# A fused embedding, selective-scan and feed-forward kernel: its schedule rebuilt, with step sizes and inputs saved to DRAM tile by tile

## The chip, the cores and the metric

The kernel runs on one core of one Trainium2 chip. The metric is the device time of one execution in microseconds (us), the median of three runs. Everything is fp32.

## What is computed

There are 64 batches of 324 tokens with 192 features: 196 image patches and 128 text tokens. For each batch, cut to what matters:

```python
h = concat(conv16x16(image) + conv_b + pos, where(match, emb[predicted_token], 0))   # 324 x 192
xn = layernorm(h)
xp, z = split(xn @ W_in)                       # 384 each
xp = silu(xp)
dt_r, Bm, Cm = split(xp @ W_x)                 # 48, 16, 16
dt = softplus(dt_r @ W_dt + b_dt)              # 384
state = exp(dt * A) * state + dt * xp * Bm     # over the 324 tokens, 384 x 16 states
y = (sum_n state * Cm + D * xp) * silu(z)
h = h + layernorm(xn + y @ W_out) * gamma + beta
out = h + gelu(layernorm(h) @ W0 + b0) @ W1 + b1
```

## The kernel before

**Steps and units.** The scan of a batch is cut into 16 units (`UNITS`), each of 128 partitions (32 inner channels by 4 states) and 3 x 324 = 972 elements. A "step" is the time of one batch's 16 units, and its slots are numbered j = 0 to 15. In the step of batch b the engines also work for other batches: for a = b + 1 (`ahead`: the projections that make its step sizes dt and inputs u), for f = b + 2 (`front`: the patch convolution, the first layernorm and a projection), and for c = b - 1 (`behind`: the output projection, second and third layernorm and the feed-forward part). The program writes out by hand, for every engine, in which slot each piece is issued; an engine works strictly through its own list, and semaphores join the lists. 60 of the 64 steps stand in a hardware loop of two steps.

**The loop of one unit j.** ScalarE (ACT) makes `dA` = exp(dt * A) into PSUM (`decay`, L606, three instructions); GpSimd (POOL) makes `dBx` (`drive`, L516); VectorE (DVE) scans in place (`scan`, L937) and multiplies by C (`weigh`, L947); TensorE (PE) sums over the states with a fold matrix (`sums`, L741, and the D * xp term, L740) into one of two PSUM banks. There are two state buffers, so `decay` of unit j + 2, the first thing that ACT does in slot j, waits for `weigh` of unit j. When all units of one 128-channel group are folded (after units 7, 11 and 15 for groups 0, 1 and 2), DVE multiplies the sum by silu(z) (`gate`, L954).

**The other work.** All other matmul results go through two PSUM banks (`work`, `WORK = 2`) in the fixed order of the list `ORDER`, the banks alternating: an item can only start on PE when the item two places before it was drained. The items: `X1`, `X0` (dt_r; B and C), `D0` to `D2` (dt before softplus), `Z0` to `Z2` (z), `M0` to `M2` (xp), `T`, `U` (transposes), `P0` (convolution), `O0`, `O1` (output projection), `F0` to `F5` and `G0`, `G1` (feed-forward). ACT drains all but P0, O and G, which DVE drains (`embed`, `mixed`, `output`). ACT needs another function table for SiLU, for Ln (in the softplus) and for GELU, and loads the exp table again after each.

**SP** (the DMA queue) writes dt and u of the next batch to DRAM (`dt_blocks`, `u_blocks`) and reads them back, each row copied to four partitions, in four chunks (`dt_rep`, `u_rep`), each into a place that the running batch has finished with.

## Time and profile before

| | |
|---|---|
| median of 3 runs | 4982.06 us (4980.31 to 4985.32) |
| the profiled execution | 4982.27 us, its span 4980.5 us |
| busy in the span | DVE 77%, POOL 75%, PE 74%, ACT 67%, PE weight loads 41% |
| TensorE clock granted | 0.836 of full speed, mean |
| DMA | 464.60 MB moved, mean 93 GB/s |

No engine is near full: each waits for the others in turn. So the chains of waits within one step count, and the busy shares only say how far they could be shortened. "Idle before" an instruction is the time its engine stood still ahead of it, and the arrow names who released it. The granted TensorE clock changes between two levels (0.5, which is 1.2 GHz, and 1.0, which is 2.4 GHz), so one matmul has two durations.

### The profile page before, as it was taken

What the parts mean: (1) busy time and instruction counts of PE and PEld (TensorE: products, weight loads), DVE (VectorE), ACT (ScalarE), POOL (GpSimd) and SP (SyncE); (2) the same over time, 40 slices, a digit from 0 to 9 for tenths busy, and PEclk for the clock granted to TensorE, in tenths of its full rate; (3) what the DMA queues carried; (4) which work ended last, traced back from release to release, by engine and by line L of the source; (5) the groups of instructions that cost most, each with busy time, mean ns of one, the idle gap of its engine ahead of it and who ended that gap; (6) DMA issues with size and microseconds to landing.
All of it is one profiled execution on the core that took longest, in us unless ns stands there. A gap on an engine that the chain in (4) does not pass through costs nothing.

```text
span 4980.5 us, 64070 instructions
## 1 busy us (share of the span) xinstructions
PE 3674.4 (74%) x16549; PEld 2041.0 (41%) x16549; DVE 3833.6 (77%) x3768; ACT 3331.6 (67%) x5957; POOL 3750.2 (75%) x2785
## 2 busy tenths in 40 slices
PE   3577777777777777777777777777777777777776
PEld 2243443443443443443443443443443443443433
DVE  5677877778778778777778777778777778778775
ACT  1567667667667677676677677677677677676673
POOL 3778778778777787787787787787787787787774
PEclk9788888888888888888888888888888888888887
DMA  2332232232232232332332332332332332322320
GB/s 55 112 105 85 99 105 84 97 107 83 95 112 77 97 115 74 100 115 72 101 112 74 103 107 77 105 106 79 105 105 79 105 102 82 105 93 91 100 86 25
DMA packets 194639, 464.60 MB, mean 93 GB/s; under 512 B 30357, under 2 KB 103892, under 8 KB 194608
## 3 DMA queue, kind: packets, MB, share of 16 engines
q1 hardware_dynamic: 189008, 463.57, 28.3%
q0 software_dynamic: 5600, 0.67, 0.1%
q8 instruction: 13, 0.21, 0.0%
q14 instruction: 18, 0.15, 0.0%
HBM read 388.14 MB, written 82.18 MB: 94 GB/s over the span
## 4 chain that ended last, share of the span: by engine, by line
PE 38%; ACT 22%; DVE 20%; issue 14%; POOL 3%; DMA 1%; DVEq 1%; SPq 0%; ACTq 0%; POOLq 0%
PE work L754 19%; DVE states L937 10%; ACT states L606 9%; PE y_ps L741 6%; PE work L817 5%; DVE big L947 4%; PE work L793 3%; ACT xn L613 3%; DVE stats L927 2%; PE y_ps L740 2%; PE work L762 2%; ACT L651 2%; ACT L684 2%; ACT L680 2%; ACT corr L679 1%
## 5 line engine op out<-in xcount | busy, mean ns | idle before, releaser
L516 POOL TENSOR_TENSOR big<-big,bcr 128x972 f32<-128x972 f32 x1024 | 2303.7, 2255 | 759.3 <-DVE states L937 574.0
L937 DVE TENSOR_TENSOR_SCAN states<-states,big 128x972 f32<-128x972 f32 x1024 | 2233.9, 2182 | 256.8 <-ACT states L606 256.8
L606 ACT ACTIVATE states<-big,A 128x324 f32<-128x324 f32 x3072 | 1471.0, 521 | 851.0 <-DVE big L947 849.4
L741 PE MATMUL y_ps<-big,fold 128*32 128x324 f32 x6144 | 1031.9, 527 | 326.1 <-DVE big L947 326.1
L947 DVE TENSOR_TENSOR big<-states,bcr 128x972 f32<-128x972 f32 x1024 | 1191.4, 1163 | 71.1 <-DVE states L937 7.3
L754 PE MATMUL work<-xT,w_in 96*128 96x324 f32 x1536 | 654.1, 586 | 213.5 <-ACT xz L622 132.3
L754 PEld LDWEIGHTS work<-xT,w_in 96*128 96x128 f32 x1536 | 376.6, 257 | 495.2 <-ACT xz L622 164.7
L741 PEld LDWEIGHTS y_ps<-big,fold 128*32 128x32 f32 x6144 | 222.1, 119 | 850.9 <-DVE big L947 481.5
L954 DVE TENSOR_TENSOR yz<-y_ps,xz 128x324 f32<-128x324 f32 x192 | 94.0, 490 | 549.7 <-PE y_ps L741 549.7
L762 PE MATMUL work<-ident,xn 98*96 98x98 f32 (+1 forms) x768 | 134.7, 330 | 454.0 <-ACT xn L613 454.0
L754 PE MATMUL work<-x2T,w 96*128 96x324 f32 x1536 | 459.4, 449 | 0.6 <-ACT x2T L641 0.6
L628 ACT ACTIVATE gT<-work,b 128x324 f32<-128x324 f32 x384 | 203.6, 530 | 334.7 <-PE work L754 328.2
L773 PE MATMUL work<-w,gT 128*128 128x192 f32 x2304 | 415.0, 335 | 11.5 <-ACT gT L697 11.5
L773 PEld LDWEIGHTS work<-w,gT 128*128 128x128 f32 x2304 | 377.6, 192 | 78.3 <-ACT gT L697 45.2
L754 PEld LDWEIGHTS work<-x2T,w 96*128 96x128 f32 x1536 | 287.1, 194 | 197.5 <-issue 91.5
L622 ACT ACTIVATE xz<-work 128x324 f32<-128x324 f32 x384 | 160.4, 434 | 267.9 <-PE work L754 267.8
L762 PEld LDWEIGHTS work<-ident,xn 98*96 98x96 f32 (+1 forms) x768 | 95.3, 162 | 547.1 <-issue 322.3
L817 PE MATMUL work<-convw,img 128*128 128x192 f32 x1536 | 272.4, 335 | 6.1 <-issue 6.0
L817 PEld LDWEIGHTS work<-convw,img 128*128 128x128 f32 x1536 | 253.6, 193 | 39.8 <-issue 39.8
L793 PE MATMUL work<-xz,w_dt_rows 128*48 128x324 f32 x384 | 166.6, 587 | 108.2 <-ACT xz L654 108.2
L773 PE MATMUL work<-w_out,yz 128*128 128x192 f32 x1152 | 207.9, 336 | 44.7 <-DVE yz L954 44.7
L927 DVE BATCH_NORM_STATS2 stats<-res 128x6 f32<-128x192 f32 x384 | 112.6, 349 | 152.6 <-POOL res L551 146.0
(123 smaller groups left out, 4336.2 us busy)
## 6 DMA issues: line engine op xcount, KB each, us to landing
big<-dt_blocks SPq DMA_DIRECT2D x256, 486.0 KB, 5.2
big<-u_blocks SPq DMA_DIRECT2D x256, 486.0 KB, 4.4
bcr<-bc_rows SPq DMA_DIRECT2D x128, 648.0 KB, 4.9
img<-img_dram SPq DMA_DIRECT2D x64, 588.0 KB, 7.1
u_blocks<-u SPq DMA_DIRECT2D x256, 121.5 KB, 3.8
dt_blocks<-dt SPq DMA_DIRECT2D x256, 121.1 KB, 2.4
out_dram<-obuf SPq DMA_DIRECT2D x64, 147.0 KB
out_dram<-obuf SPq DMA_DIRECT2D x64, 96.0 KB
```

The costliest lines, as they stand in the source:

```text
L516: nc.gpsimd.tensor_tensor(rows3(dBx[:, r, :]), rows3(u_rep[:, chunk, :]), bcr[:, b.par, 0, q, None, :].broadcast_to([P, ROWS, NTOK]), ALU. ...
L606: last = nc.scalar.activation(states[:, buf, t], dt_rep[:, chunk, t], ACT.Exp, scale=A[:, e, q:q + 1])
L628: nc.scalar.activation(gT[:, m, :], bank[:, 0:NTOK], ACT.Identity, bias=b0[:, m:m + 1])\
L741: last = nc.tensor.matmul(y[BLOCK * i:BLOCK * i + BLOCK, :], fold[:], prod[:, j % PRODS, r * NTOK:(r + 1) * NTOK], start=False, stop=(q == ...
L754: last = nc.tensor.matmul(bank[:, 0:NTOK], weights[:, k, n0:n0 + P], x[:, k, :], start=(k == 0), stop=(k == 1))
L762: last = nc.tensor.transpose(bank[0:CH, t0:t0 + n], x[0:n, t, k * CH:(k + 1) * CH], ident[0:n, 0:n])
L773: last = nc.tensor.matmul(bank[:, i * C:(i + 1) * C], x[:, k, t0:t0 + P], weights[:, k, :], start=(k == 0), stop=(k == n - 1))
L793: last = nc.tensor.matmul(bank[0:n, 0:NTOK], rows_of[:, k, :], xz[:, a.par, k, :], start=(k == 0), stop=(k == KD - 1))
L817: last = nc.tensor.matmul(bank[:, t * C:(t + 1) * C], img[:, f.par, t0:t0 + P], convw[:, k, :], start=(k == 0), stop=(k == KT - 1))
L927: nc.vector.bn_stats(stats[:, which, t, :], x[:, t, :]).then_inc(stat_done[which], 1)
L937: nc.vector.tensor_tensor_scan(states[:, buf, 0:UNIT], states[:, buf, 0:UNIT], dBx[:, j % DRIVES, :], 0.0, ALU.mult, ALU.add).then_inc(sca ...
L947: nc.vector.tensor_tensor(rows3(prod[:, r, :]), rows3(states[:, buf, 0:UNIT]), bcr[:, b.par, 1, q, None, :].broadcast_to([P, ROWS, NTOK]), ...
```

## The change

The program keeps its units, tiles and matmuls and moves pieces to other slots.

- **PE.** X1 and X0 go from slot 3 to slot 0, O from 0 to 1, D from 4 to 3, P0 from 11 to 4, Z from 0 to 7, T from 14 to 11, M from 15 to 12, and both G from 12 and 13 to 13. The bias b1 of the last projection is added by a one-row matmul in each G tile, instead of by a GpSimd addition. `ORDER` follows.
- **ACT.** The drains move along (Z to slot 7, T to 11, M to 12, the first layernorm to 8). The one SiLU of a step over all six tiles of a batch, in slot 2, becomes a burst in slot 14, with two SiLU instructions of half the size between two table loads: the xp of batch f and the z of batch a.
- **DVE.** The gates stand ahead of the scans of slots 9, 13 and 1, where they stood behind the scans of slots 8, 12 and 0. `embed` goes from slot 12 to 6, `mixed` from 1 to 2, and `output` from slot 14 to slot 0 of the step after.
- **POOL.** The small pieces move along; the bias addition is gone.
- **SP.** dt and u are written with three DMAs each, one for a 128-channel tile and with a semaphore of its own, where four were written over all tiles. A chunk is read as soon as the tiles that it needs have landed. The output is stored at the start of the step after.

First place: PE's list around D2, in the loop; `sums` is `y_ps<-big,fold`. Before, D2 (slot 4) is followed by the sums of units 4 and 5:

```order
L800 MATMUL work<-dt_rows,w_dt 128x324 [waits drained1]
L734 REGISTER_ALU
L741 MATMUL y_ps<-big,fold 32x324 [waits prod_done]
L740 MATMUL y_ps<-xz,d_diag 128x324 [waits y_read]
L741 MATMUL y_ps<-big,fold 32x324 x2
L734 REGISTER_ALU
L741 MATMUL y_ps<-big,fold 32x324 [waits prod_done]
```

Now, D2 (slot 3), the sums of unit 3, P0 and the sums of unit 4:

```order
L817 MATMUL work<-dt_rows,w_dt 128x324 [waits drained0]
L758 MATMUL y_ps<-big,fold 32x324 [waits prod_done]
L758 MATMUL y_ps<-big,fold 32x324 x2
L825 MATMUL work<-convw,img 128x192 [waits drained1,img_in1]
L825 MATMUL work<-convw,img 128x192 x11
L758 MATMUL y_ps<-big,fold 32x324 [waits prod_done]
L757 MATMUL y_ps<-xz,d_diag 128x324 [waits y_read]
```

The convolution now stands one unit's sums behind D2, which waits for ACT to drain D0 (`drained0`).

Second place: PE's list around Z. Before, in slot 0, Z2 (the sixth row) is followed by the sums of unit 0:

```order
L754 MATMUL work<-xT,w_in 128x324 [waits drained0]
L754 MATMUL work<-xT,w_in 128x324
L754 MATMUL work<-xT,w_in 128x324 [waits drained1]
L754 MATMUL work<-xT,w_in 128x324
L94 REGISTER_ALU
L754 MATMUL work<-xT,w_in 128x324 [waits drained0]
L754 MATMUL work<-xT,w_in 128x324
L734 REGISTER_ALU
L94 REGISTER_ALU [waits prod_done]
L740 MATMUL y_ps<-xz,d_diag 128x324 [waits y_read]
```

Now, in slot 7, with the sums of unit 7 and the transpose U behind it:

```order
L771 MATMUL work<-xT,w_in 128x324 [waits drained0]
L771 MATMUL work<-xT,w_in 128x324
L771 MATMUL work<-xT,w_in 128x324 [waits drained1]
L771 MATMUL work<-xT,w_in 128x324
L771 MATMUL work<-xT,w_in 128x324 [waits drained0]
L771 MATMUL work<-xT,w_in 128x324
L758 MATMUL y_ps<-big,fold 32x324 [waits prod_done]
L758 MATMUL y_ps<-big,fold 32x324 x2
L779 MATMUL work<-ident,xn 96x98 [waits drained1,xn2_done]
```

Z2 waits for the drain of Z0, and the sums of unit 7, which the gate ahead of scan 9 needs, stand behind Z2.

Third place: ACT's drains of Z. Before, in slot 1, with the decay of unit 4 and the SiLU behind them:

```order
L622 ACTIVATE xz<-work 128x324 [waits filled0]
L622 ACTIVATE xz<-work 128x324 [waits filled1]
L94 REGISTER_ALU
L622 ACTIVATE xz<-work 128x324 [waits filled0]
L601 REGISTER_ALU
L94 REGISTER_ALU [waits dt_in1]
L606 ACTIVATE states<-big,A 128x324 [waits prod_done]
L606 ACTIVATE states<-big,A 128x324 x2
L651 ACT_TABLE_LOAD
```

Now, from the decay of unit 8 and the softplus of slot 6 to the drains of Z in slot 7:

```order
L617 ACTIVATE states<-big,A 128x324 [waits prod_done]
L617 ACTIVATE states<-big,A 128x324 x2
L680 ACTIVATE corr<-th 128x972 [waits sp_act]
L681 ACT_TABLE_LOAD
L685 ACTIVATE dt<-th 128x972 [waits dt_saved2,u_done,dt_saved1,dt_saved0]
L686 ACT_TABLE_LOAD
L617 ACTIVATE states<-big,A 128x324 [waits prod_done]
L617 ACTIVATE states<-big,A 128x324 x2
L624 ACTIVATE xn<-res,shift,rstd 128x192 [waits shift_done2,rstd_done2]
L624 ACTIVATE xn<-res,shift,rstd 128x192 x2
L633 ACTIVATE xz<-work 128x324 [waits filled0,y_read]
L633 ACTIVATE xz<-work 128x324 [waits filled1]
```

The drain of Z0 (the row with `filled0,y_read`) stands behind the softplus with its two table loads, a decay and a layernorm.

The diff, cut to its core:

```diff
-ORDER = (["O0", "O1", "Z0", "Z1", "Z2", "X1", "X0", "D0", "D1", "D2", "U0", "U1"] + [f"F{m}" for m in range(6)]
-         + ["P0", "G0", "G1", "T0", "T1", "M0", "M1", "M2"])
+ORDER = (["X1", "X0", "O0", "O1", "D0", "D1", "D2", "P0", "Z0", "Z1", "Z2", "U0", "U1"] + [f"F{m}" for m in range(6)]
+         + ["T0", "T1", "M0", "M1", "M2", "G0", "G1"])
...
+
+                    for chunk in range(CHUNKS):
+                        wait_sp(dt_in[chunk], b.count(16, 16))
+                    wait_sp(dt_done, a.count(1, 1))
+                    for k in range(KD):
+                        sp.dma_start(blocks(dt_d, k, 1), dt[:, k, 1:NTOK]).then_inc(dt_saved[k], 16)
+                    for chunk in range(2):
+
+                        wait_sp(dt_saved[chunk], a.count(16, 16))
+                        wait_sp(dA_done, b.count(UNITS, QUADS * (chunk + 1)))
+                        sp.dma_start(dt_rep[:, chunk, :], all_states(dt_d, chunk)).then_inc(dt_in[chunk], 16)
+                    wait_sp(dt_saved[2], a.count(16, 16))
...
-                    if j == 1 and s.ahead:
-                        if s.behind:
-                            act.wait_ge(y_read, c.count(KD, KD))
-                        gates(a, "Z", KD)
-                    if j == 2 and s.ahead:
-                        nc.scalar.preload_act_table_set("silu_and_others")
-                        wait_drained(act, s, "Z1")
-                        wait_drained(act, s, "Z2")
-                        nc.scalar.activation(xz[:, a.par], xz[:, a.par], ACT.Silu).then_inc(silu_done, 1)
-                        nc.scalar.preload_act_table_set("exp_and_others")
...
+                    if j == 7 and s.ahead:
+                        if s.behind:
+                            act.wait_ge(y_read, c.count(KD, KD))
+                        gates(a, "Z", KD)
                     if j == 8 and s.behind:
                         turned("U", x2T)
+                    if j == 8 and s.front:
+                        wait(act, x_posted, s.batch.count(1, 1))
+                        normalise(f, 0, h[:, f.par], xn[:, f.par], xn_done)
...
+                    if j == 11 and s.front:
+                        turned("T", xT)
...
+                    if j == 12 and s.front:
                         if s.scan:
-                            act.wait_ge(fold_done, s.batch.count(UNITS, 3 * QUADS))
+                            act.wait_ge(fold_done, s.batch.count(UNITS, 2 * QUADS + 1))
                         gates(f, "M", 0)
+                    if j == 14 and (s.front or s.ahead):
+                        nc.scalar.preload_act_table_set("silu_and_others")
+                        for item in ("M1", "M2") if s.front else ("Z1", "Z2"):
+                            wait_drained(act, s, item)
+                        if s.front:
+                            nc.scalar.activation(xz[:, f.par, 0:KD], xz[:, f.par, 0:KD], ACT.Silu).then_inc(silu_done, 1)
+                        if s.ahead:
+                            nc.scalar.activation(xz[:, a.par, KD:2 * KD], xz[:, a.par, KD:2 * KD], ACT.Silu)\
+                                .then_inc(gate_done, 1)
+                        nc.scalar.preload_act_table_set("exp_and_others")
 
...
+                        if bias is not None:
+                            nc.tensor.matmul(bank[:, i * C:(i + 1) * C], ones_row[:], bias, start=True, stop=False)
                         for k in range(n):
-                            last = nc.tensor.matmul(bank[:, i * C:(i + 1) * C], x[:, k, t0:t0 + P],
-                                                    weights[:, k, :], start=(k == 0), stop=(k == n - 1))
+                            last = nc.tensor.matmul(bank[:, i * C:(i + 1) * C], x[:, k, t0:t0 + P], weights[:, k, :],
+                                                    start=(k == 0 and bias is None), stop=(k == n - 1))
...
+                    if j == 1 and s.behind:
+                        pe.wait_ge(y_read, c.count(KD, KD))
+                        to_tokens("O", yz, w_out, KD, 0)
+                        to_tokens("O", yz, w_out, KD, 1)
+                    if j == 3 and s.ahead:
                         wait_drained(pe, s, "X1")
...
+                    if j == 4 and s.front:
+                        pe.wait_ge(img_in[f.par], f.plus(2).pair_count(16))
+                        bank, full = begin(s, "P0")
...
+                    if j == 7 and s.ahead:
+                        project("Z", range(3), w_in, xT, KD)
...
-                    if j == 12 and s.behind:
-                        pe.wait_ge(gelu_done, c.count(1, 1))
-                        to_tokens("G", gT, w1, KH, 0)
-                    if j == 13 and s.behind:
-                        to_tokens("G", gT, w1, KH, 1)
-                    if j == 14 and s.front:
                         pe.wait_ge(xn_done, f.count(3, 3))
                         turn("T", xn[:, f.par])
-                    if j == 15 and s.front:
+                    if j == 12 and s.front:
                         wait_drained(pe, s, "T0")
                         wait_drained(pe, s, "T1")
                         project("M", range(3), w_in, xT)
+                    if j == 13 and s.behind:
+                        pe.wait_ge(gelu_done, c.count(1, 1))
+                        to_tokens("G", gT, w1, KH, 0, b1[0:1, :])
+                        to_tokens("G", gT, w1, KH, 1, b1[0:1, :])
 
             run(pe, step)
...
             def gate(b, k):
 
+                dve.wait_ge(gate_done, b.count(1, 1))
                 dve.wait_ge(fold_done, b.count(UNITS, (8, 12, 16)[k]))
                 nc.vector.tensor_tensor(yz[:, k, :], y_ps[:, y_bank(b, k), 0:NTOK], xz[:, b.par, KD + k, :], ALU.mult)\
                     .then_inc(y_read, 1)
...
-                    dve.wait_ge(out_stored[c.par], c.pair_count(32) + 1)
-                    dve.wait_ge(h2b_done, c.count(1, 1))
-                    sum_tokens("G", h_post[:, c.par], obuf[:, c.par])
+                    dve.wait_ge(out_stored[e.par], e.pair_count(32) + 1)
+                    sum_tokens((2, 1), res, obuf[:, e.par])
...
+                    if j == 1 and s.behind:
+                        gate(c, 2)
+                    if j == 9 and s.scan:
+                        gate(s.batch, 0)
+                    if j == 13 and s.scan:
+                        gate(s.batch, 1)
                     if s.scan:
                         scan(s.batch, j)
-                    if j == 0 and s.behind:
-                        gate(c, 2)
-                    if j == 1 and s.behind:
+                    if j == 0 and s.out:
+                        output()
+                    if j == 2 and s.behind:
                         mixed()
                     if j == 5 and s.behind:
                         second()
-                    if j == 8 and s.scan:
-                        gate(s.batch, 0)
-                    if j == 12 and s.scan:
-                        gate(s.batch, 1)
-                    if j == 12 and s.front:
+                    if j == 6 and s.front:
                         embed()
-                    if j == 14 and s.behind:
-                        output()
                     if s.scan:
                         weigh(s.batch, j)
```

## Rows read from the trace of the kernel before

**Rows 1.** The page's head: span, busy time of each engine.

```profile
span 4980.5 us, 64070 instructions
...
PE 3674.4 (74%) x16549; PEld 2041.0 (41%) x16549; DVE 3833.6 (77%) x3768; ACT 3331.6 (67%) x5957; POOL 3750.2 (75%) x2785
```

**Rows 2.** The page's part 4: the chain that ended last, by engine.

```profile
PE 38%; ACT 22%; DVE 20%; issue 14%; POOL 3%; DMA 1%; DVEq 1%; SPq 0%; ACTq 0%; POOLq 0%
```

**Rows 3.** Timeline of DVE: start us, us, instruction, [idle before <- releaser].

```profile
272.92 0.50 DVE L954 TENSOR_TENSOR yz<-y_ps,xz 128x324 f32<-128x324 f32 x1 [5.53 <-PE y_ps L741]
...
4778.99 0.49 DVE L954 TENSOR_TENSOR yz<-y_ps,xz 128x324 f32<-128x324 f32 x1 [5.53 <-PE y_ps L741]
```

**Rows 4.** Groups of DVE from 2470.23 to 2545.59: busy, mean ns | idle before.

```profile
L937 DVE TENSOR_TENSOR_SCAN states<-states,big 128x972 f32<-128x972 f32 x16 | 34.9, 2181 | 4.0 <-ACT states L606 4.0
L947 DVE TENSOR_TENSOR big<-states,bcr 128x972 f32<-128x972 f32 x16 | 18.6, 1164 | 1.2 <-DVE states L937 0.2
L927 DVE BATCH_NORM_STATS2 stats<-res 128x6 f32<-128x192 f32 x6 | 1.8, 350 | 2.3 <-POOL res L551 2.2
L954 DVE TENSOR_TENSOR yz<-y_ps,xz 128x324 f32<-128x324 f32 x3 | 1.5, 490 | 9.0 <-PE y_ps L741 9.0
```

**Rows 5.** Timeline of DVE around two waits of one step.

```profile
2493.67 0.88 DVE L927 BATCH_NORM_STATS2 stats<-res 128x6 f32<-128x192 f32 x3 [2.24 <-POOL res L551]
...
2526.76 0.55 DVE L963 TENSOR_TENSOR h<-work,pos 128x384 f32<-128x384 f32 x1
...
2528.56 1.14 DVE L947 TENSOR_TENSOR big<-states,bcr 128x972 f32<-128x972 f32 x1
```

**Rows 6.** Timeline of ACT, slots 2 to 7 of one step.

```profile
2483.34 1.28 ACT L651 ACT_TABLE_LOAD   x1
...
2487.77 1.44 ACT L606 ACTIVATE states<-big,A 128x324 f32<-128x324 f32 x3
...
2499.43 1.45 ACT L606 ACTIVATE states<-big,A 128x324 f32<-128x324 f32 x3
2500.82 1.00 ACT L679 ACTIVATE corr<-th 128x972 f32<-128x972 f32 x1
...
2505.45 1.44 ACT L606 ACTIVATE states<-big,A 128x324 f32<-128x324 f32 x3
2506.84 1.41 ACT L613 ACTIVATE xn<-res,shift,rstd 128x192 f32<-128x192 f32 x3
```

**Rows 7.** Timeline of PE in the same step.

```profile
2478.98 2.53 PE L754 MATMUL work<-xT,w_in 96*128 96x324 f32 x4 [2.13 <-ACT xz L622]
...
2486.51 1.84 PE L793 MATMUL work<-xz,w_dt_rows 128*48 128x324 f32 x6 [0.69 <-ACT xz L654]
...
2502.82 1.30 PE L741 MATMUL y_ps<-big,fold 128*32 128x324 f32 x6 [2.07 <-DVE big L947]
2508.37 1.31 PE L762 MATMUL work<-ident,xn 98*96 98x98 f32 x6 [4.25 <-ACT xn L613]
...
2513.17 3.54 PE L754 MATMUL work<-x2T,w 96*128 96x324 f32 x12
2516.63 0.75 PE L741 MATMUL y_ps<-big,fold 128*32 128x324 f32 x6
...
2521.45 4.17 PE L817 MATMUL work<-convw,img 128*128 128x192 f32 x24
...
2526.23 4.17 PE L773 MATMUL work<-w,gT 128*128 128x192 f32 x24
...
2546.22 3.19 PE L773 MATMUL work<-w_out,yz 128*128 128x192 f32 x18 [0.69 <-DVE yz L954]
```

**Rows 8.** Stretches of 4 us: busy us of PE, PEld, DVE, ACT, POOL; PEclk; DMA.

```profile
2480.00:2484.00 4.00, 4.00 (x14) 1.61 (x16) 3.77 (x4) 2.44 (x5) 3.10 (x6) 0.50 0.00 0
...
2512.00:2516.00 4.00, 4.00 (x14) 2.19 (x14) 3.79 (x4) 0.88 (x2) 3.83 (x3) 0.90 0.47 105
```

**Rows 9.** Who waited for whom: us in total, times, longest.

```profile
POOL big L516 <- DMA big<-u_blocks: 133.2, 46, 12.5
```

More of the change, by code:

```diff
@@ L75, with __init__ @@
 class Step:
-    def __init__(self, batch, first, front=True, ahead=True, scan=True, behind=True):
+    def __init__(self, batch, first, front=True, ahead=True, scan=True, behind=True, out=True):
         self.batch, self.front, self.ahead, self.scan, self.behind = batch, front, ahead, scan, behind
+        self.out = out
         kinds = (FRONT if front else {}) | (AHEAD if ahead else {}) | (BEHIND if behind else {})
@@ L377, in step @@
             def step(s, load=True):
-                f, a, b, c = s.batch.plus(2), s.batch.plus(1), s.batch, s.batch.plus(-1)
+                f, a, b, c, e = (s.batch.plus(k) for k in (2, 1, 0, -1, -2))
+                if s.out:
+                    for item in (2, 1):
+                        bank, uses = s.work(item)
+                        wait_sp(drained[bank], uses + 1)
+                    sp.dma_start(out_d[e.index(), 0:NPATCH, :].rearrange("(t p) c -> p t c", p=TP),
+                                 obuf[0:TP, e.par, 0:2, :]).then_inc(out_stored[e.par], 16)
+                    sp.dma_start(out_d[e.index(), NPATCH:NTOK, :], obuf[:, e.par, 2, :])\
+                      .then_inc(out_stored[e.par], 16)
                 if s.ahead:
@@ L445, in _ @@
             step(POST)
+            step(OUT)
             for q in range(2):
@@ L680, in step @@
                         nc.scalar.preload_act_table_set("natural_log")
-                        wait(act, dt_saved, a.count(64, 0))
+                        for k in range(KD):
+                            wait(act, dt_saved[k], a.count(16, 0))
                         wait(act, u_done, a.count(1, 0))
@@ L781, in step @@
                         sums(s.batch, j - 1)
-                    if j == 0 and s.behind:
-                        pe.wait_ge(y_read, c.count(KD, KD))
-                        to_tokens("O", yz, w_out, KD, 0)
-                        to_tokens("O", yz, w_out, KD, 1)
                     if j == 0 and s.ahead:
-                        project("Z", range(3), w_in, xT, KD)
-                    if j == 3 and s.ahead:
                         pe.wait_ge(silu_done, a.count(1, 1))
@@ L957, in step @@
             def step(s):
-                f, c = s.batch.plus(2), s.batch.plus(-1)
+                f, c, e = s.batch.plus(2), s.batch.plus(-1), s.batch.plus(-2)
                 def embed():
-                    wait(dve, posted, s.batch.count(2, 2))
+                    wait(dve, h_posted, s.batch.count(1, 1))
                     bank = wait_filled(dve, s, "P0")
```

179 lines of the change are left out of this document (80 added, 99 removed).

## The prediction

> **What bounds the kernel now.** The page's head comes first: the busiest engine, DVE, works 77% of the span, POOL 75%, PE 74% and ACT 67% [rows 1]. So a step is longer than any engine's work, and the chain that ended last confirms it: PE 38%, ACT 22%, DVE 20% and 14% of issue take turns on it [rows 2]. Next comes the length of a step. The same gate (group 1) starts at 272.92 in the second step and at 4778.99 sixty steps later [rows 3], so a step takes 4506.07 / 60 = 75.10 us. The groups of DVE in one step (2470.23 to 2545.59, 75.36 us) say what DVE waits for: 9.0 us for PE's sums ahead of the gates, 4.0 for ACT's decay, 2.2 for POOL [rows 4]. That is 15.2 us, and without it a step of DVE's own work and its small gaps is 75.36 - 15.2 = 60.2 us. I count in this form: a step is 60.2 plus DVE's waits. One slot is a scan of 2.18 and a weigh of 1.16 [rows 4], with the gaps 3.37; work that DVE does behind a scan starts 2.1 after the scan's start.
>
> **The durations.** On ACT a decay takes 1.39 from its start to the next start, the softplus part of slot 6 takes 2505.45 - 2500.82 = 4.63 with its two table loads, a SiLU burst 2487.77 - 2483.34 = 4.43, a layernorm about 1.35, one drain of 324 columns 0.45 [rows 6]. PE has two speeds. The sums of a unit took 1.30 in one place and 0.75 in another; two matmuls of 324 columns take 1.1 fast (F, six in 3.54) and about 2.3 slow (Z2) [rows 7], in a stretch whose clock was 0.50, that is 1.2 GHz [rows 8]. The slow places stand behind idle time: 2.1, 2.07 and 4.25 us [rows 7]. After the restart at 2508.37 the clock had risen at about 2512.8 (0.90 over 2512 to 2516 [rows 8]), 4.4 us later; I take 4.7. The convolution's 24 records take 0.171 each fast [rows 7] and by the ratio of sums about 0.29 slow.
>
> **What the change removes.** The waits of the gates as they are now, 9.0 us, since a gate stands a slot later and P0 and M no longer stand ahead of the sums it needs; and the waits of the two tail scans on ACT. If nothing took their place, the step would be about 62. But PE's and ACT's lists make new chains; each is followed here against DVE's natural time.
>
> *Second layernorm (slots 3 to 5).* From decay 5 through ACT's layernorm and two POOL instructions to DVE's statistics it is 2493.67 - 2487.77 = 5.9 [rows 5, 6]; DVE gets there after 3.37 + 2.1 = 5.47. **Wait 0.45.**
>
> *P0 to embed (slots 4 to 6).* D2 waits for ACT to drain D0, behind decay 6: 1.39 and two passes of 0.45, 2.3 after the slot starts. PE has stood idle since D1, some 7 us, so it restarts slow: D2 1.1, sums 1.3, then P0: 2.3 us slow (8 records) and 16 x 0.171 = 2.8 fast. P0 is full at 2.3 + 2.4 + 5.1 = 9.8. DVE wants it after a slot, 1.0 and 0.45 of the second layernorm and 2.1, at 6.9. **Wait 2.9.** It was hidden before by the later place of `embed`. The embedding itself takes 2528.56 - 2526.76 = 1.8 as before [rows 5].
>
> *Z to gate 0 (slots 6 to 9).* This is the largest. From the start of decay 8: 1.39, softplus 4.63, decay 9 1.39, layernorm 1.35, drain of Z0 0.45: 9.2. Only then can Z2 start; PE has finished Z1 at about 3 and idled 6 us, so Z2 takes 2.3 and the sums of unit 7 1.3: 12.8. DVE stands ready at the gate after two slots, 6.7. **Wait 6.0.** Queued behind the gate: scan 9 and, through `y_read`, the sums of unit 8.
>
> *F to scan 14.* From the gate on: decay 11 starts at 3.8, F0 to F5 with ACT's drains end at 11.2 (three items take 3.5 [rows 7], and PE waits once for a drain), decay 13 at 12.5, T's drains 13.25, the GELU burst (as the SiLU's) 17.65, decay 14 19.05. Scan 14 is due at 0.4 + 4 x 3.37 + 3.37 + 0.4 = 17.7. **Wait 1.4.**
>
> *M to scan 15.* M2 waits for the drain of M0 behind decay 14, at 19.5, after 4.4 us of idle PE: slow, 2.2. Its drain and decay 15 end at 23.5; scan 15 is due at 22.5. **Wait 1.0.** The next step's first scan then starts at 26.9.
>
> *G to output and gate 2.* From 21.7: sums 1.3 slow, then G0 and G1 with the bias: 36 records and 6 more for three bias matmuls (the 192 columns that every record of G0's 4.17 has [rows 7]; 1.0 us new). Four of 42 slow: G1 is full at 30.65, 3.8 into the step, where `output` wants it at 2.1. The sums of units 13, 14 and 15 stand behind G (2.05), so gate 2 goes at 5.85, not at 3.9. **Wait 1.95** for both.
>
> *X and O to mixed.* X1 and X0 take 3.4 (the first 1.84 [rows 7]), sums 1.2, O 3.2 [rows 7]: full at 13.75, against 11.7 for the first half. **Wait 1.45.** The SiLU burst of slot 14 ends 2.6 into the step with decay 1 behind it at 4.0; scan 1 starts at 6.25, so it costs nothing. The Trainium skill's "ScalarE: Activation LUTs" (What ACT_TABLE_LOAD costs) has each switch at a load of 1.28 us and a drain of 1.38, 2.66 in all. The loads here are 1.28 and the rows show no drain behind them (table, SiLU, table in 4.43). By the page the burst would end 2.7 later, decay 1 at 6.7, and the step would be some 0.4 longer, about 5017 for the kernel.
>
> Sum of the waits: 0.45 + 2.9 + 6.0 + 1.4 + 1.0 + 1.95 + 1.45 = 15.15, so a step takes 60.2 + 15.2 = 75.4, against 75.1. Sixty steps: **+18**.
>
> **What costs nothing.** POOL loses an addition and its work is 3750.2 / 64 = 58.6 us a step [rows 1], under DVE's 60.2; its drives run up to three units ahead, so only a delay of some 9 us in one place would reach a scan. SP's writes (six instead of eight, the first chunk read before the last tile has landed) bring the chunks of the next batch earlier. POOL waited for u 133.2 us in 46 times [rows 9], but ahead of a drive that DVE needs three units later. Were that cover gone, it would cost up to those 133.2. In the prologue it gains 1 to 2 us.
>
> **The ends** (estimates from the waits above). Prologue: SiLU after three projections instead of six, of 1.1 to 1.2 each, -4. First step: the silu burst between decays 0 and 1, waits at embed and gate 0, +7. Second step, which had more waits than the others and now has no output, -7. Last two: no Z in the last, so no wait at gate 0, +1 and -5. In all -8, within 15 either way.
>
> The profiled run was 4982.27 with a span of 4980.5, 0.2 from the median of 4982.06, so I take +18 - 8 = +10 from the median: **4992**. That is no change that could be told: 0.2% (10 us) is about what a measurement of this kernel can tell from no change.
>
> **Rivals.**
>
> *PE warm (0.24).* PE is slow at three restarts in my sum. If the clock stayed at its upper level there, P0 is full 1.95 sooner, gate 0 goes 1.8 sooner (Z2 1.2, sums 0.6), and the chain from M2 to mixed is 2.2 shorter: 5.95 a step, 357 in all, 4635. For it: X1, behind 0.69 us of idle time, ran fast (1.84 for six records). Against it: the idle times in my count are 7, 6 and 4.4 us, and behind 4.25 us PE was slow [rows 7]. Partly warm gives 4750 to 4930.
>
> *PE has room, and its waits go (0.08).* A list that is looser by a slot takes DVE's waits for PE away; left are 0.45, 0.7 (decay 9 behind the softplus) and 1.4: 62.7 a step, 60 x 12.4 = 744 less, about 4240. For it: the weight loads are busy 41% only [rows 1] and DVE is the fullest. Against it: the order of Z2, ahead of unit 7's sums. The Trainium skill's "Perfetto Trace Analysis" (Identifying the Most-Contended Engine) judges TensorE by its weight loads, not by matmul time, and by that rule PE has headroom and DVE is the one to relieve.
>
> *The clock returns late (0.20), slower.* After the restart at 2478.98 it was still 0.50 through 2480 to 2484 [rows 8] and came back about 6.5 us after it. With 6.5 instead of 4.7 at D2, Z2 and M2, P0 and G are 0.7 later each and the first F items 0.9: 2.3 a step, 5130. Partly: 5060. It decides, as slower by over 0.2%, once the three places cost 0.2 us a step more than I count.
>
> *My forecast (0.48)*, its own range 4930 to 5050, by gaps of 0.05 us at some twenty handovers in a step (+1 us a step at most) and 1 us of error in the two large waits.
>
> **Chances.** Of my forecast's 0.48, 0.13 lie below 4972, 0.12 within 4972 to 4992 and 0.23 above (the small handovers add, none takes away). The warm rival gives 0.23 to faster and, where it is nearly nothing, 0.01 to the same; the loose one 0.08 to faster; the late one 0.20 to slower. Faster: 0.13 + 0.23 + 0.08 = 0.44; same: 0.12 + 0.01 = 0.13; slower: 0.23 + 0.20 = 0.43. The range leaves out the 0.08 and the far ends of the other two: 4660 to 5110.
>
> **What would show it.** In the changed kernel: DVE's gate 0, ahead of scan 9, waits about 6 us for `y_ps` in every step, with Z2 and the sums in slow records ahead of it; `embed` waits about 3 us for P0; gates 1 and 2 wait 0 and some 0.5; `output` waits 1 to 2 us for G; the step is 75.4; table loads stay six a step; POOL's idle time grows. The forecast is wrong if gate 0 waits under 4 us, if the records of P0 are all at 0.17, or if scans wait for `dBx`, which would mean that POOL is late.

## The result

The changed kernel takes 5389.03 us (median of 4 runs, 5387.51 to 5390.08) against 4983.63 (4 runs beside it, 4980.31 to 4985.32): a ratio of 1.0814, 95% interval 1.0795 to 1.0833. It is 8% slower, where I had forecast 4992 us and a range up to 5110. (Two runs below have one execution far outside the others, 9106 us in the first filled run and 17449 us with the tiled writes; their medians count it, their ratios leave it out.)

The head of the profile after and its chain by engine, the lines that answer to [rows 1, 2]:

```profile
span 5386.4 us, 65008 instructions
...
PE 3983.8 (74%) x16933; PEld 2292.5 (43%) x16933; DVE 3871.3 (72%) x3768; ACT 3350.3 (62%) x6023; POOL 3668.5 (68%) x2722
...
PE 58%; ACT 18%; DVE 13%; issue 10%; POOL 0%; ACTq 0%; DMA 0%; DVEq 0%; SPq 0%; POOLq 0%
```

DVE's work is nearly what it was (3871 against 3834 us, 38 of the 406), so the rest of the 406 us are waits. PE has 309 us more busy time and its share of the chain rose from 38 to 58%. Who DVE waited for in the whole kernel: us in total, times, longest.

```profile
DVE yz L973 <- PE y_ps L758: 425.1, 126, 6.4
DVE h L982 <- PE work L825: 310.5, 64, 26.3
DVE obuf L991 <- PE work L792: 279.9, 125, 28.5
DVE states L955 <- ACT states L617: 217.0, 123, 2.4
DVE res L991 <- PE work L792: 94.5, 126, 2.4
```

The waits of one step, from DVE's timeline:

```profile
2489.22 2.19 DVE L955 TENSOR_TENSOR_SCAN states<-states,big 128x972 f32<-128x972 f32 x1 [2.27 <-ACT states L617]
2493.96 2.19 DVE L955 TENSOR_TENSOR_SCAN states<-states,big 128x972 f32<-128x972 f32 x1 [1.28 <-ACT states L617]
2501.50 0.56 DVE L991 TENSOR_TENSOR obuf<-work,res 128x384 f32<-128x384 f32 x1 [1.97 <-PE work L792]
2504.16 0.36 DVE L991 TENSOR_TENSOR obuf<-work,res 128x192 f32<-128x192 f32 x1 [2.11 <-PE work L792]
2506.02 0.49 DVE L973 TENSOR_TENSOR yz<-y_ps,xz 128x324 f32<-128x324 f32 x1 [0.42 <-PE y_ps L758]
2513.01 0.56 DVE L991 TENSOR_TENSOR res<-work,x_post 128x384 f32<-128x384 f32 x1 [1.03 <-PE work L792]
2513.99 0.36 DVE L991 TENSOR_TENSOR res<-work,x_post 128x192 f32<-128x192 f32 x1 [0.42 <-PE work L792]
2526.11 0.88 DVE L945 BATCH_NORM_STATS2 stats<-res 128x6 f32<-128x192 f32 x3 [0.47 <-POOL res L571]
2535.05 0.56 DVE L982 TENSOR_TENSOR h<-work,pos 128x384 f32<-128x384 f32 x1 [4.50 <-PE work L825]
2551.10 0.50 DVE L973 TENSOR_TENSOR yz<-y_ps,xz 128x324 f32<-128x324 f32 x1 [6.37 <-PE y_ps L758]
...
5008.70 0.50 DVE L973 TENSOR_TENSOR yz<-y_ps,xz 128x324 f32<-128x324 f32 x1 [6.36 <-PE y_ps L758]
```

Gate 0 starts at 2551.10 and, thirty steps later, at 5008.70: a step takes 81.92 us, against 75.10 [rows 3] and 75.4 forecast. Every wait stands where the forecast had it, and they sum to 20.84 us instead of 15.15 (60.2 + 20.8 = 81.0; of the last 0.9, 0.6 is DVE's busy time, which is 38 us longer over 64 steps, and the rest small gaps).

PE behind those waits, from M2 to the output, with the restart ahead of P0 one step later, and then stretches of 1 and 2 us (busy us of PE, PEld, DVE, ACT, POOL; PEclk; DMA share; GB/s):

```profile
2489.59 2.53 PE L771 MATMUL work<-xT,w_in 96*128 96x324 f32 x4 [3.80 <-ACT xz L633]
...
2493.28 1.00 PE L790 MATMUL work<-b,ones_row 1*128 1x192 f32 x2
2494.22 4.21 PE L792 MATMUL work<-w,gT 128*128 128x192 f32 x12
2498.36 0.95 PE L790 MATMUL work<-b,ones_row 1*128 1x192 f32 x2
2499.24 2.22 PE L792 MATMUL work<-w,gT 128*128 128x192 f32 x12
2501.39 0.59 PE L790 MATMUL work<-b,ones_row 1*128 1x192 f32 x2
...
2525.93 1.45 PE L817 MATMUL work<-dt_rows,w_dt 48*128 48x324 f32 x2 [7.05 <-ACT relu L671]
```

```profile
2444.00:2446.00 2.00, 1.96 (x8) 0.69 (x8) 1.68 (x7) 1.31 (x4) 2.00 (x2) 0.50 0.00 0
...
2450.00:2452.00 2.00, 2.00 (x10) 2.00 (x10) 0.00 (x0) 0.03 (x1) 1.86 (x3) 0.66 0.00 0
...
2470.00:2472.00 2.00, 2.00 (x7) 0.65 (x6) 1.90 (x2) 1.90 (x5) 2.00 (x2) 0.54 0.27 92
...
2499.00:2500.00 1.00, 1.00 (x7) 0.76 (x6) 0.52 (x1) 0.99 (x2) 0.23 (x1) 0.93 0.00 0
```

Twelve records of G took 4.21 us while slow and 2.22 fast: 0.35 us for a slow record of 192 columns, not my 0.29. The restart ahead of P0 (2525.93, in the step before at 2444.0) was followed by half the clock (0.50, that is 1.2 GHz) until about 2451.3, 7.3 us later, not 4.7. The restart at Z's last third (2465.3) had the clock back at 2471.8, 6.5 us later, the one at M2 (2489.59) at 2499.1, 9.5 later, in the second of G's three tiles. The three matmuls of the bias (two records each) took 1.00, 0.95 and 0.59 us, 2.5 a step and not 1.0.

### The profile page after: what moved, and what is told of

It is laid out like the page before. It is cut to its first block, busy times and chain, and to the rows that moved or that the text cites. A ratio compares the mean times of both kernels' runs of the same rounds, so it can differ in the third digit from the quotient of the medians.

```text
span 5386.4 us, 65008 instructions
## 1 busy us (share of the span) xinstructions
PE 3983.8 (74%) x16933; PEld 2292.5 (43%) x16933; DVE 3871.3 (72%) x3768; ACT 3350.3 (62%) x6023; POOL 3668.5 (68%) x2722
## 4 chain that ended last, share of the span: by engine, by line
PE 58%; ACT 18%; DVE 13%; issue 10%; POOL 0%; ACTq 0%; DMA 0%; DVEq 0%; SPq 0%; POOLq 0%
PE work L771 14%; PE work L792 14%; PE y_ps L758 10%; PE work L825 8%; DVE states L955 6%; ACT states L617 6%; PE work L806 4%; DVE big L965 3%; PE work L790 3%; PE y_ps L757 2%; DVE stats L945 2%; PE work L817 2%; ACT xn L624 2%; PE work L779 2%; ACT L705 2%
## 5 line engine op out<-in xcount | busy, mean ns | idle before, releaser
L771 PE MATMUL work<-xT,w_in 96*128 96x324 f32 x1536 | 638.7, 564 | 649.5 <-ACT xz L633 611.9
L758 PE MATMUL y_ps<-big,fold 128*32 128x324 f32 x6144 | 965.2, 517 | 191.2 <-DVE big L965 191.1
L771 PEld LDWEIGHTS work<-xT,w_in 96*128 96x128 f32 x1536 | 336.7, 236 | 903.6 <-ACT xz L633 676.3
L792 PE MATMUL work<-w,gT 128*128 128x192 f32 x2304 | 555.9, 405 | 0.0
L792 PEld LDWEIGHTS work<-w,gT 128*128 128x128 f32 x2304 | 485.7, 239 | 66.8 <-issue 66.8
L817 PE MATMUL work<-dt_rows,w_dt 48*128 48x324 f32 x384 | 179.9, 583 | 442.6 <-ACT relu L671 442.6
L825 PEld LDWEIGHTS work<-convw,img 128*128 128x128 f32 x1536 | 391.9, 280 | 71.0 <-issue 71.0
L825 PE MATMUL work<-convw,img 128*128 128x192 f32 x1536 | 410.8, 449 | 6.1 <-issue 6.0
L973 DVE TENSOR_TENSOR yz<-y_ps,xz 128x324 f32<-128x324 f32 x192 | 94.5, 492 | 425.2 <-PE y_ps L758 425.1
L817 PEld LDWEIGHTS work<-dt_rows,w_dt 48*128 48x128 f32 x384 | 74.9, 227 | 521.7 <-ACT relu L671 476.3
L991 DVE TENSOR_TENSOR obuf<-work,res 128x384 f32<-128x384 f32 (+1 forms) x128 | 58.5, 458 | 279.9 <-PE work L792 279.9
L982 DVE TENSOR_TENSOR h<-work,pos 128x384 f32<-128x384 f32 x64 | 35.7, 558 | 310.5 <-PE work L825 310.5
L508 POOL TENSOR_SCALAR veps<-mv 128x3 f32<-128x3 f32 x192 | 47.3, 247 | 248.8 <-DVE mv L948 243.3
```

Source lines behind the costliest of these rows:

```text
L758: last = nc.tensor.matmul(y[BLOCK * i:BLOCK * i + BLOCK, :], fold[:], prod[:, j % PRODS, r * NTOK:(r + 1) * NTOK], start=False, stop=(q == ...
L771: last = nc.tensor.matmul(bank[:, 0:NTOK], weights[:, k, n0:n0 + P], x[:, k, :], start=(k == 0), stop=(k == 1))
L792: last = nc.tensor.matmul(bank[:, i * C:(i + 1) * C], x[:, k, t0:t0 + P], weights[:, k, :], start=(k == 0 and bias is None), stop=(k == n ...
L817: nc.tensor.matmul(bank[:, 0:NTOK], w_dt[:, k * P:(k + 1) * P], dt_rows[:], start=True, stop=True).then_inc(full, 1)
L825: last = nc.tensor.matmul(bank[:, t * C:(t + 1) * C], img[:, f.par, t0:t0 + P], convw[:, k, :], start=(k == 0), stop=(k == KT - 1))
```

## The experiments

Theory at this point: P0, G and the bias are slower than I counted since the clock stays low longer. Rival: z, queued late, is the cause, and the rest follows. Each run of a group stood on one chip beside the kernel before (4982 to 4984 us in all of them).

**An early Z.**

```
-ORDER: "D0", "D1", "D2", "P0", "Z0", "Z1", "Z2"    (Z in slot 7 on PE and ACT)
+ORDER: "Z0", "Z1", "Z2", "D0", "D1", "D2", "P0"    (Z in slot 2)
```

> The changed kernel with Z (its three matmul pairs and ACT's drains) in slot 2 instead of slot 7, and nothing else moved. Theory A (order of the lists): gate 0 waits 6.4 us a step because the sums of unit 7 stand behind Z2, and Z2 behind an ACT drain; with Z away that wait is gone and only 0.7 us of scan 9 behind the softplus is left. Step 81.9 - 5.7 = 76.2, kernel about 5389 - 350 = 5040. Rival (PE has too much matmul time in a step, wherever it stands): the wait moves on and the time stays within 0.5% of 5389.

5175.9 us, ratio to before 1.0388 (1.037 to 1.0405), 213 below the changed kernel. The gates' waits fell from 425 to 81 us, but those for ACT's decay rose from 217 to 371 and those for POOL from 36 to 102. I had expected 350 us less. Of the 344 us that the gates gave back, 131 were lost again at other waits.

**Matmuls of zero weights where PE stood idle.** They add nothing to an open sum; their only effect is that PE is busy ahead of its next work. In the first run 11 stand ahead of D2, 9 ahead of Z2 and 6 ahead of M2; in the second only those ahead of D2.

```
+def keep(k, n, quads=0):
+    for _ in range(n):
+        nc.tensor.matmul(y[...], zeros[:], filler, start=False, stop=False)
...
+if k == 2 and s.scan:
+    keep(0, 11)
```

> The changed kernel with filler matmuls in three places where PE stands idle: 11 ahead of D2 (7.05 us idle), 9 ahead of Z2 (6.04 us), 6 ahead of M2 (3.8 us). A filler is a matmul of 324 columns with 32 zero weight columns, added to an open sum, so the output does not change. Theory B (clock): the three restarts are slow because PE stood idle; kept busy, PE stays at 2.4 GHz, P0 takes 4.2 instead of 6.5 us, Z2 and sums 1.9 instead of 3.7, G 7.5 instead of 10.8, and embed's wait falls by 3, gate 0's by 1.9, scan 15's by 1.1, output's by 2.8: 8.8 us a step, kernel about 4830. Rival (these matmuls are slow for another reason, such as operands fetched while DMA and GpSimd use the memory): the records stay at 0.34 us, and the fillers only delay D2, Z2 and M2: 5389 or up to 2% more.

> The changed kernel with the 11 fillers ahead of D2 alone. Theory B: P0 runs fast, embed waits 1.5 instead of 4.5 us; Z2 and M2 restart slow as before. 3 us a step less, kernel about 5210. Rival: no gain, or what is gained at embed is lost again at the gate that follows, since P0 only ends sooner and the chain behind it is ACT's: 5389.

4882.18 us (0.9797; 0.9777 to 0.9816) and 5179.31 us (1.0394; 1.0377 to 1.0411), 52 above and 31 below what I expected. More work for PE made the kernel 507 us faster. The granted clock rose from 0.791 to 0.953 over the span. The same records in the first run:

```profile
2445.85 4.17 PE L838 MATMUL work<-convw,img 128*128 128x192 f32 x24
...
2486.56 0.59 PE L801 MATMUL work<-b,ones_row 1*128 1x192 f32 x2
2487.08 2.22 PE L803 MATMUL work<-w,gT 128*128 128x192 f32 x12
2489.22 0.59 PE L801 MATMUL work<-b,ones_row 1*128 1x192 f32 x2
```

P0 is back at the 4.17 us of before [rows 7], G's first tile went from 4.21 to 2.22. So the low clock is what made them late. Not everything is the clock's: in the filled run the scan of slot 14 still waits 2.09 us (2.27 without the filling) and gate 0 still 4.63.

The second run fills only ahead of P0. DVE's waits for P0 and for the gates, and PE's wait ahead of the last third of Z and M, in the whole kernel:

```profile
DVE h L995 <- PE work L838: 132.9, 64, 26.1
DVE yz L986 <- PE y_ps L760: 424.9, 126, 6.4
PE work L782 <- ACT xz L635: 611.4, 125, 6.1
```

The embedding's wait fell from 310.5 to 132.9 us, and neither the gates' (425.1 before the edit) nor PE's idle time ahead of Z2 and M2 (611.9) moved. So P0's lateness is not what makes PE idle ahead of Z2: an earlier P0 is worth its own wait.

**The transfers.** The tiled writes added to the kernel before, and taken out of the changed one.

```
-for i in range(P // BLOCK):
-    sp.dma_start(blocks(u_d, 0)[i], u[BLOCK * i:BLOCK * i + BLOCK, :, :]).then_inc(u_saved, 16)
-wait_sp(u_saved, a.count(64, 64))
+for k in range(KD):
+    sp.dma_start(blocks(u_d, k, 0), u[:, k, :]).then_inc(u_saved[k], 16)
```

> The kernel before with the DMA part of the change alone: dt and u written by three DMAs, one per 128-channel tile, each with its own semaphore, and a chunk read once its tiles have landed. Theory: hidden behind drives that are ahead, 4983 within 0.2%. Rival: POOL's waits for u (133 us in all) were partly on the path and get shorter: up to 1% faster; or the strided writes land later: slower by about the same.

> The changed kernel with its transfers put back: the four DRAM writes of dt and of u over all tiles, one semaphore each, one wait ahead of the reads. Theory (the step decides; POOL and ACT are a chunk ahead and the gate and decay work of a slot does not wait for the first chunk): the same within 0.3% of 5389 us. Rival, from the run of the kernel before with tiled writes (ratio 1.0061): the transfers cost about 0.6% here too, so this run is near 5357 us, 32 us faster. A step of DVE of 81.9 us and the waits for PE (yz 425, h 310, obuf 280 us in all) must be seen unchanged by either.

5021.98 us with a wide scatter (4986.87 to 5036.62 in the eight executions of the ratio; 1.0061, 1.0037 to 1.0084), and 5385.52 us (1.0808; 1.079 to 1.0826). In the kernel before, the tiled writes cost 0.6% (0.4 to 0.8), where I had expected at most 0.2; why, these runs do not show. In the changed one, where DVE waits for PE anyway, they are hidden (3.5 us, less than the intervals are wide). POOL's wait for u shows it:

```profile
POOL big L524 <- DMA big<-u_blocks: 200.1, 64, 13.8
```

That is the kernel after with the old writes; with the tiled ones it is 359.9 us, against 133.2 [rows 9]. 160 us more of POOL's waiting reached nothing.

**The same filling in the kernel before.** 3, 4 and 4 zero-weight matmuls in slots 5 to 7, 2 ahead of U, 3 ahead of T and 1 ahead of M.

> The kernel before, with matmuls of zero weights added to open accumulation groups (values unchanged) in slots 5, 6, 7 (3, 4 and 4 of them), ahead of U (2), T (3) and M (1), some 17 of 0.17 us or 2.9 us a step. Theory (the granted clock falls after PE's idle stretches and this lengthens the chains DVE waits for, before as after): DVE's waits of 14.9 us a step shrink by 3 to 4.5 us, 63 steps x 4 = 250 us, so 4690 to 4790 us. Rival (the clock only harms the changed order; the fillers cost what they take on chains that DVE waits for): 4980 to 5100 us. If the theory holds, the changed order with fillers (4882) no longer beats the order before with them.

4817.04 us (0.9671; 0.9655 to 0.9687). Filling gives the kernel before 165 us (4982.45 beside it) and the changed one 507. With both filled, the changed order is still 65 us slower; the two have 17 and 26 zero-weight matmuls in a step and at different places, so this compares them only roughly.

**The bias.**

```
-to_tokens("G", gT, w1, KH, 0, b1[0:1, :])
+to_tokens("G", gT, w1, KH, 0)
```

> The changed kernel without the one-row matmuls that add b1 to the output (so its output lacks b1). Recorded in the forecast: 1.0 us a step for them, which gives 5389 - 64 = 5325 us. Read from the trace after: 1.00, 0.96 and 0.59 us, about 2.3 to 2.5 us a step on PE's chain ahead of the output's waits, which gives 5389 - 63 x 2.35 = 5240 us. If the output's waits (obuf 280 and res 94.5 us in all) fall and the first result after is unchanged, the one-row matmuls are hidden or the clock falls further instead.

> The changed kernel with b1 added by POOL again and no one-row matmuls (the output is whole, unlike in the run without the bias). If the 3.4 us a step of that run belong to the one-row matmuls and POOL has the 1 us to spare, it is the same: 5175 us, within 0.3%. Rival: POOL's extra operation and DVE's wait for it take some back: 5190 to 5240 us.

> The changed kernel with the zero-weight matmuls of the filled run (4882 us) and b1 added by POOL. What is left is the changed order with a clock that stays up and no one-row matmuls. If those cost only their own 1.6 us a step at full clock: 4882 - 100 = 4780 us, below the kernel before with such matmuls (4817). If they cost what they did without them (214 us): 4670 us. If they are hidden now, 4882 us.

5175.14 us (1.0387; 1.037 to 1.0405) without b1, 5174.51 (1.0383; 1.0369 to 1.0398) with POOL adding it as before, 4760.52 (0.9552; 0.9539 to 0.9566) with POOL's b1 and PE filled. The three one-row matmuls cost 214 us, 3.4 us a step; at full clock 122, 1.9 a step. Without b1, DVE's wait for the output, the restart at M2 in one step, and PE's clock behind it:

```profile
DVE obuf L991 <- PE work L792: 66.6, 63, 24.8
```

```profile
2475.12 2.53 PE L771 MATMUL work<-xT,w_in 96*128 96x324 f32 x4 [3.80 <-ACT xz L633]
```

```profile
2480.00:2484.00 4.00, 4.00 (x22) 4.00 (x21) 3.90 (x3) 3.97 (x5) 2.17 (x1) 0.84 0.33 124
```

The wait for the output fell from 279.9 to 66.6 us, which is all of the 214. Behind the same 3.80 us of idle time the clock was back at about 2481.3, 6.2 us after the restart and not 9.5. So the one-row matmuls cost their own time and another 3.3 us of half clock for G.

**The bias in the kernel before**, and its control, in which POOL's addition is a copy and no matmul is added:

```
-nc.gpsimd.tensor_tensor(h_post[:, c.par], res[:], b1[:, None, :].broadcast_to([P, 3, C]), ALU.add)
+nc.gpsimd.tensor_copy(h_post[:, c.par], res[:])
...
+nc.tensor.matmul(bank[:, i * C:(i + 1) * C], ones_row[:], bias, start=True, stop=False)   (first kernel only)
```

> The kernel before with b1 added by the one-row matmuls of the change, and POOL's addition turned into a copy: one part of the change alone. In the trace before, DVE's output addition waits for nothing in the steady step. If the one-row matmuls harm wherever they stand (3.4 us a step): 4983 + 214 = 5197 us. If they harm only because the changed order reads the output right behind PE: 4983 to 5020 us.

> The kernel before with POOL's addition of b1 turned into a copy and no one-row matmuls (its output lacks b1). The run of before with one-row matmuls was 41 us faster than before; POOL's operation fell from 1.40 to 0.66 us, 47 us over 63 steps. If POOL is the reason: 4940 us here too. If the one-row matmuls kept the clock up (0.860 against 0.836): 4983 us here, clock 0.836.

4943.2 us (0.9919; 0.9905 to 0.9934), and 4983.6 (0.9999; 0.9989 to 1.0009). The same three matmuls that cost 214 us in the changed kernel gain 41 in the kernel before. POOL's shorter operation is not the reason, since the control moved nothing. I had expected 4983 to 5020 or 5197, and no gain. What differs is the matmuls and the clock, 0.860 against 0.836, and DVE's waits at the gates, 492 against 550 us.

**All together, and the embedding.** The combined kernel has the early Z, POOL's b1, the embedding a slot later, and zero-weight matmuls (4 ahead of D2, 3, 4 and 4 in slots 5 to 7, 6 ahead of U and of M2); the bare one is the same without them. The edit of the late embedding:

```
-if j == 6 and s.front:     (DVE)
+if j == 7 and s.front:
     embed()
-if j == 7 and s.front:     (POOL)
+if j == 8 and s.front:
     norm(f, 0)
-if j == 8 and s.front:     (ACT, behind the first half of hidden() now)
+if j == 10 and s.front:
     normalise(f, 0, h[:, f.par], xn[:, f.par], xn_done)
```

> The changed kernel with five edits: Z back in slot 2 (as in the run with an early Z), zero-weight matmuls ahead of D's third tile (4), in slots 5 to 7 (3, 4, 4), ahead of U (6) and M's third tile (6), b1 added by POOL again instead of by one-row matmuls, and the embedding's P and h one slot later. If the causes (late z, low clock, one-row matmuls) are separate, DVE's waits of 20.8 us a step fall to 8 to 11: 68 to 71 us a step, 4450 to 4650 us. If they are one chain that only hands its delay on, as the run with an early Z showed for 213 of 350 us, 4700 to 4850 us. Above 4882 us the edits cancel each other.

> The combined kernel (4656 us) without its zero-weight matmuls: early Z, POOL's b1, the embedding a slot later. If clock and order add up, its time is that of the run with an early Z (5176) less the bias's 214: 4960 us, so 300 us of the combined gain are the clock's. If PE, which was busy 92% there, keeps the clock up by its own work in this order: 4700 to 4800 us. If the early Z and the late embedding only hand delays on: 5050 us or more.

> The changed kernel with the embedding a slot later: DVE's h (slot 7 instead of 6), POOL's first norm (slot 8) and ACT's normalisation (slot 10) follow; PE's P0 stays. If h's wait of 4.5 us a step only goes away: 5389 - 283 = 5106 us. If P0's end is hidden but the time comes back at gate 0 behind it (6.36 us now): 5389 us, within 0.5%. If removing it also keeps PE's clock up, as the combined kernel (4652) suggests: below 5050 us.

> The changed kernel with the early Z and POOL's b1, without the late embedding. If the two add up (213 and 214 us): 4962 us. If the early Z pays more once PE is less loaded: 4800 to 4900 us. If both take from the same wait: 5050 to 5170 us. The combined kernel (4652) minus this one is what the late embedding is worth there.

> The changed kernel with the late embedding and POOL's b1, Z at its place in slot 7. If the parts add up, it is the run of the late embedding alone less 214 us. Gate 0's wait for late z must stay (400 us in all or more); if it falls below 200 us, the late z was not its cause but P0 ahead of it on PE.

| kernel after, with | us | ratio to before (95%) | below 5389 |
|---|---|---|---|
| combined and filled | 4656.47 | 0.9343 (0.932 to 0.9365) | 733 |
| combined, bare | 4652.23 | 0.9336 (0.9322 to 0.9349) | 737 |
| late embedding alone | 4965.64 | 0.9967 (0.9954 to 0.9979) | 423 |
| early Z and POOL's b1 | 4898.31 | 0.9833 (0.9816 to 0.9849) | 491 |
| late embedding and POOL's b1 | 4720.43 | 0.9473 (0.9457 to 0.9489) | 669 |

My theory of separate causes fell here: early Z is worth 213 alone and 68 on top of the two others, and the late embedding, whose wait is 4.5 us a step, is worth 6.8. ACT, DVE and PE in the changed kernel, around gate 0:

```profile
2538.03 1.44 ACT L617 ACTIVATE states<-big,A 128x324 f32<-128x324 f32 x3 [6.11 <-DVE big L965]
2539.41 1.00 ACT L680 ACTIVATE corr<-th 128x972 f32<-128x972 f32 x1
2540.43 1.28 ACT L681 ACT_TABLE_LOAD   x1
2541.72 1.01 ACT L685 ACTIVATE dt<-th 128x972 f32<-128x972 f32 x1
2542.75 1.28 ACT L686 ACT_TABLE_LOAD   x1
2544.05 1.44 ACT L617 ACTIVATE states<-big,A 128x324 f32<-128x324 f32 x3
2545.43 1.41 ACT L624 ACTIVATE xn<-res,shift,rstd 128x192 f32<-128x192 f32 x3
2546.74 0.74 ACT L633 ACTIVATE xz<-work 128x324 f32<-128x324 f32 x2
```

```profile
2536.86 1.14 DVE L965 TENSOR_TENSOR big<-states,bcr 128x972 f32<-128x972 f32 x1
```

```profile
2538.72 2.45 PE L771 MATMUL work<-xT,w_in 96*128 96x324 f32 x8
2547.21 2.53 PE L771 MATMUL work<-xT,w_in 96*128 96x324 f32 x4 [6.04 <-ACT xz L633]
```

DVE is held 4.50 us at the embedding, and slot 6's weigh (2536.86) stands behind it. ACT's next decay waits 6.11 us for this weigh, and its softplus, next layernorm and Z's drains stand behind the decay. PE has run two thirds of Z at full speed and then idles 6.04 us for the first drain, restarts at half clock, and gate 0 waits 6.37. The same place with the embedding a slot later, ACT, PE and DVE:

```profile
2485.11 1.44 ACT L617 ACTIVATE states<-big,A 128x324 f32<-128x324 f32 x3
...
2493.96 0.74 ACT L633 ACTIVATE xz<-work 128x324 f32<-128x324 f32 x2
```

```profile
2494.43 1.36 PE L771 MATMUL work<-xT,w_in 96*128 96x324 f32 x4 [0.71 <-ACT xz L633]
```

```profile
2483.90 1.17 DVE L965 TENSOR_TENSOR big<-states,bcr 128x972 f32<-128x972 f32 x1
...
2488.21 0.56 DVE L982 TENSOR_TENSOR h<-work,pos 128x384 f32<-128x384 f32 x1 [1.04 <-PE work L825]
...
2496.59 0.50 DVE L973 TENSOR_TENSOR yz<-y_ps,xz 128x324 f32<-128x324 f32 x1 [1.99 <-PE y_ps L758]
```

ACT waits for nothing at the decay, PE idles 0.71 instead of 6.04 and keeps its clock (1.36 us for four records, not 2.53), and gate 0 waits 1.99. Where the 6.8 us come from is read between the restart of D2 and gate 0: 25.2 us before the edit (2525.93 to 2551.10) and 17.4 with it (2479.18 to 2496.59), 7.8 less, of which 1.0 comes back elsewhere in the step. Of the 7.8, 4.5 are the wait for P0, which no longer stands ahead of slot 6's weigh, 1.8 are the embedding itself (2535.05 to 2536.86), which DVE now does while ACT is at its softplus, and about 1.5 are Z2 and the sums behind it at full clock. The clock is the smallest part. P0 itself is no faster (6.39 us against 6.48); PE works at it while ACT runs, so it has no long gap ahead of Z2. Z is still in slot 7 here, and the gates' waits fell from 425 to 196 us all the same. The pieces of POOL and ACT that the edit moves along are not on this path: from decay 8 to Z's first drain ACT takes 8.7 us before the edit (2538.03 to 2546.74) and 8.9 with it (2485.11 to 2493.96).

In the bare combined kernel the filling is worth nothing any more (4652.23 against 4656.47), though the clock is 0.840 against 0.945: what the filled one takes from five of DVE's waits (177 us: for ACT's decay, POOL's drive, both projections and P0), it adds at the gates, which wait 214 us instead of 43. I had expected 4700 us at best for the bare one.

## Why the prediction was wrong

**The place of each wait was right**, and so were two sizes: gate 0 at 6.37 (6.0 forecast) and the second layernorm at 0.47 (0.45). Mixed was 1.45, as forecast. The writes, POOL and the burst cost nothing, as forecast; the SiLU burst of slot 14 held no scan, and the two table loads in the rows above are 1.28 us each. Of the page of the Trainium skill that I weighed there, "ScalarE: Activation LUTs" (What ACT_TABLE_LOAD costs), the load agrees; its drain of 1.38 us shows behind neither load, where the next instruction starts 1.29 and 1.30 us after the load's start.

**The steps that failed are the duration of PE's slow stretches**, "4.7 us after a restart" with a slow record at 0.29, **and the price of the bias matmuls**, 1.0. I took the first from one restart of the kernel before, at 2508.37 [rows 7, 8], and had seen another of 6.5 us and made a rival of it. The changed kernel's restarts took about 7.3, 6.5 and 9.5 us. Four terms of the sum came out short: embedding 4.50 instead of 2.9, output 1.97 + 2.11 instead of 1.95, scans 14 and 15 3.55 instead of 2.4 and gate 2 0.42 more. Those are 5.3 of the 5.7 us that the waits exceed the forecast, gate 0 the rest. The embedding's and scan 15's share is the clock's: with PE filled, P0 took 4.17 us instead of 6.48 and scan 15 waited for nothing. Scan 14's 2.27 instead of 1.4 is not: in the filled run it still waits 2.09. F0 to F5, with ACT and PE waiting for each other in turn, ended 12.0 us after gate 0 and not 11.2, and 11.8 with the clock up. The filled run bounds the clock's part: 507 us came back, where the forecast's own count of the same effect was 357.

**The bias matmuls** were sized at 1.0 us a step by the number of records of 192 columns. They took 2.5, and taking them out gave 3.4, all of it at the output's wait, since they stand in the slow stretch, straight ahead of the first tile that DVE waits for, and the clock comes back 3.3 us sooner without them. This 3.4 against 1.0 is more than the whole miss of the output's term (4.08 against 1.95). In the kernel before, the same matmuls gain 41 us, so the price belongs to the place.

**The rival "the clock returns late"** had the right mechanism and sign and too small a size (5130): it took 6.5 us for each restart, the old price of a record and the old price of the bias. "PE warm" is what the filled run is, with the forecast's own count of its gain 357 us and the run's 507. "PE has room" fell: with weight loads busy 43% of the span, PE was 58% of the chain. The Trainium skill's "Perfetto Trace Analysis" (Identifying the Most-Contended Engine), which judges TensorE's headroom by its weight loads and its share of the peak and not by matmul time, points at DVE here. The runs do not bear that out: each thing that took work off PE's waited-for places, or moved it, paid hundreds of us.

**What the sum did not show** is what stands in series. I counted the embedding's wait and gate 0's apart, each against DVE's own time, and as lengths they are apart: filled ahead of P0 alone, the first shrank and the second did not move. But both stand on one path, since the change puts the embedding ahead of slot 6's weigh: P0 on PE, the embedding and the weigh on DVE, then decay, softplus and drains on ACT, then Z2 and the sums on PE, each behind the other. PE idles 6.04 us while ACT is at it and loses its clock. That P0 comes late is part of it (even at full clock the embedding waits 1.0 to 3.3 us), and so is the order. With the embedding behind slot 7's scan, P0 and ACT's part run side by side, and the change is worth 0.33% (0.9967; 0.9954 to 0.9979) instead of costing 8%. The slowdown is thus the embedding's place more than any other single thing, and without it the other two still pay (early Z 68 us more, POOL's bias 245).

What stays open: why the restarts took unlike times (7.3, 6.5 and, without the bias, 6.2 us in the changed kernel, 4.4 and 6.5 in the one before, behind idle stretches of 7.05, 6.04, 3.80, 4.25 and 2.13), what the tiled writes cost the kernel before, and what part of the 65 us between the two filled kernels each remaining edit has.

## What to carry to other kernels

A wait's price is not its own length: name what stands behind the waiting instruction on its engine, then what stands behind that on the next, until the chain comes back to where you count again. Here an addition with a wait of 4.5 us was worth 6.8 a step, since its own time and another engine's chain stood behind it in series. Where PE idles some microseconds ahead of work that is waited for, count that work at half clock for as long as the worst restart in the trace shows, not the best, and test it cheaply with zero-weight matmuls in an open sum. And of two terms that look separate, undo both together once: early Z, late embedding and POOL's bias are 850 us as a sum and 737 together.
